# Post-norm attention and FFN block on eight cores: GpSimd computes the roots of the second norm in three parts, and the Walsh-Hadamard butterflies move to the end of each visit

## The chip, the cores and the metric

The kernel runs on the 8 cores of one Trainium2 chip, as one program with different inputs on each. Cores 0 to 3 form one die and take the first sequence, cores 4 to 7 the other and take the second. The time is the device time of the slowest core in microseconds, as the median of several executions. Nothing is exchanged between cores.

## What is computed

Two sequences of 2048 tokens of width 512 go through one layer. Attention is of the ABC kind: 16 heads, keys of 64, values of 128, and 64 memory slots whose weights come from scores `s` by a running log-sum-exp. Then follows a gated FFN whose hidden vector of 2048 goes through a Walsh-Hadamard transform. Both end in a layer norm without weights.

```python
s = clip(x @ Ws, -32, 32);  q, k, v, g = x @ Wq, x @ Wk, x @ Wv, x @ Wg
z = cumlogsumexp(s);  gate = exp(z[t-1] - z[t]);  p = exp(s - z)
ok[t] = q[t] . hk[t],   hk[t] = hk[t-1] * gate + k[t] p[t]
ov[t] = softmax(ok[t]) . hv[t],   hv[t] = hv[t-1] * gate + p[t] v[t]
x1 = layernorm(x + (rmsnorm(ov) * w * silu(g)) @ Wo)
h = silu(x1 @ W1.T) * (x1 @ W3.T)
out = layernorm(x1 + fwht(h) @ W2.T)          # (v + 1e-5) under the root
```

## The kernel before, in words

**Division.** Each core owns 512 tokens (`OWN`), four blocks of 128 (`NC` = 4). What the earlier tokens of its sequence leave behind is computed by the core itself, as sums over 12 blocks of 128 earlier tokens (`NPRE`), which a mask makes empty where they do not come before its own. Products are made in two or three terms of fp32r operands: each operand is split into a high part (a copy to fp32r, on ScalarE) and a low part (the rest, by a subtraction on VectorE or GpSimd), and `split_product` (L56 to L58) multiplies hi by hi, hi by lo and lo by hi into one bank of PSUM.

**Visits** (the first 155 us). The blocks of earlier tokens are gone through in 24 visits (`VISITS`), each for one block and one half of the 1024 score columns. TensorE computes the scores of a later visit (`pre_scores`, 12 matmuls into `bank`), then the sums of this one (`pre_sums`, 12 matmuls into `bk_ab`, `bk_ok` and `bk_ov`), which need the exponentials of the visit in both parts. In a visit VectorE does, in this order:

- one butterfly, where the visit has any (L760, see below)
- the low part of this visit's exponentials (L805, `part_lo`, which `pre_sums` of the visit waits for)
- the clip of the next visit's scores out of PSUM (L787, `clip`)
- the running sum of the exponentials (L813)
- the low parts of the packs of operands that come up (L780, `prefix_low`: blocks of earlier tokens, score weights, own tokens)
- the other butterflies (L760)
- in two of six visits, the low parts of a transformed slice (L824)

Its steps are issued from one list, so each waits behind the one ahead of it.

**Butterflies.** The Hadamard matrix is folded into W2: W2 comes as four slices of 2048 x 128 (`w2t`, 1 MB each, loaded by ScalarE's DMA queue into `proj`), each takes four levels of butterflies on VectorE and a 128-point Hadamard product on TensorE, and goes back to HBM as `w2f`. A level is two operations on 128x1024 (e = 0 the sums, e = 1 the differences), and it reads what both operations of the level before wrote. `levels_of(i)` says which levels stand in visit i: a slice spans six visits (`SLICE_VISITS`), levels 0 to 3 stand in its first four. The first slice starts one visit late: visit 0 has none, visit 1 has level 0, visit 2 level 1, visit 3 levels 2 and 3. The first operation of level 0 waits for the slice to have landed (`slice_in`).

**Attention** (155 to 500 us) runs 16 steps, four groups of heads by four blocks. For 14 of them GpSimd computes the roots of the head norm (`factor_by_power`, L502, L505 and L509: a scale, an addition, and a power of -0.5 on 128x4). The change does not touch it.

**FFN and end.** The FFN goes through 16 hidden blocks (`FB`). From block 10 on (`STAGGERED`) TensorE's last products with W2 are ordered so that token blocks 0 and 1 are finished first, then block 2, then block 3 in two halves of 256 columns (into `bk_t` and `bk_u`). Token blocks are blocks of rows of the output (`rows[:, c, :]`, 128x512). For each, VectorE adds the product to the rows (L1067), takes the statistics (L1069) and aggregates them to mean and variance (L1085, and L1092 for block 3). The roots are made by `root_last`: a scale and add (L1073) and eight steps of a fast inverse root on VectorE (`inverse_root`, L70 to L86), once for blocks 0 to 2 together, with the add of block 3's first half between its steps, and once for block 3. Then `shift` (L1088, minus mean by root) lets ScalarE norm blocks 0 to 2 (L733), VectorE norms block 3 (L1095), and SyncE stores each block when it is normed (L479, 256 KB, one queue over 16 DMA engines), and waits for all four to land.

Of the kernel before, what the change touches and what calls it, by code (L numbers as in the profile page):

```python
# [7 lines left out]
ALU = mybir.AluOpType  # L8
# [10 lines left out]
EPS = 1e-5  # L19
# [5 lines left out]
NC = OWN // P  # L25
# [36 lines left out]
ROOT_STEPS = 1 + 3 + 4  # L62
# [28 lines left out]
NORM_SCALE = ROOT_GAIN ** 2  # L91
# [149 lines left out]
def program(nc, consts, masked, gw, x_pre, x_own, x_tok, ws, wq, wkv, wg, wo, w1, w3, w2t, w2f, out):  # L241
    with ExitStack() as ctx:
        sb = lambda n, s, d=F32: ctx.enter_context(nc.sbuf_tensor(n, s, d))
        ps = lambda n, s: ctx.enter_context(nc.psum_tensor(n, s, F32))
        sem = lambda n: ctx.enter_context(nc.semaphore(n))
# [27 lines left out]
        stats, mv = sb("stats", [P, NC + 1, 6]), sb("mv", [P, NC, 2])  # L273
# [52 lines left out]
        def up_bank(j):  # L326
# [42 lines left out]
                             "h_lo_ready"))  # L369
        y_done, y_added, ln2_stat, ln2_mv, ln2_step, shift_ready, normed2, last_normed, out_stored = (  # L370
            sem(n) for n in ("y_done", "y_added", "ln2_stat", "ln2_mv", "ln2_step", "shift_ready",
                             "normed2", "last_normed", "out_stored"))
# [110 lines left out]
        def _(pool):  # L483
            def split_low(*names):

                for name in names:
                    hi, lo = parts(name)
                    pool.wait_ge(pack_hi_ready, PACK_AT[name] + 1)
                    at = span(name)
                    pool.tensor_tensor(lo[:, at], stage_of(name)[0][:, at], hi[:, at], ALU.subtract).then_inc(pack_ready, 1)  # L490
# [35 lines left out]
            pool.wait_ge(normed, NC)  # L526
            split_low(*PACKS[PACK_AT[AT_TAIL[0]]:])

        @block.scalar
        def _(act):  # L530
# [199 lines left out]

            act.wait_ge(shift_ready, 1)
            for c in range(NC - 1):
                act.activation(rows[:, c, :], rows[:, c, :], ACT.Identity, bias=shift[:, c:c + 1], scale=rstd[:, c:c + 1])\  # L733
                    .then_inc(normed2, 1)

        @block.vector
        def _(dve):
# [53 lines left out]
            for i in range(VISITS):  # L791
                s, hf, c = visit(i)
                sl = i // SLICE_VISITS
                if i == 0:
# [5 lines left out]
                    dve.wait_ge(cst_in, 48)  # L800
                levels = levels_of(i)
                for level, e in levels[:1]:
                    butterfly(sl, level, e)
                dve.wait_ge(pre_hi_ready, i + 1)
# [11 lines left out]
                prefix_low(*AFTER_VISIT.get(i, []))  # L816
                for level, e in levels[1:]:
                    butterfly(sl, level, e)
# [251 lines left out]

            def root_last(some, base, between=lambda: None):
                dve.wait_ge(ln2_mv, some.stop)
                dve.tensor_scalar(var[:, some], mv[:, some, 1], NORM_SCALE, EPS * NORM_SCALE, ALU.mult, ALU.add)\  # L1073
                    .then_inc(ln2_step, 1)
                dve.wait_ge(ln2_step, base + 1)
                inverse_root(dve, var[:, some], rstd[:, some], spare[:, some], ln2_step, base + 1, between)

# [4 lines left out]
            for c in range(NC - 1):  # L1082
                add_last(c)
                dve.wait_ge(ln2_stat, c + 1)
                dve.bn_aggr(mv[:, c, :], stats[:, c, :]).then_inc(ln2_mv, 1)  # L1085
            root_last(slice(0, NC - 1), 0, lambda: add_last(NC - 1, 0))
            dve.wait_ge(ln2_step, 1 + ROOT_STEPS)
            dve.scalar_tensor_tensor(out=shift[:, :], in0=mv[:, 0:NC - 1, 0], scalar=-1.0, in1=rstd[:, 0:NC - 1],  # L1088
                                     op0=ALU.mult, op1=ALU.mult).then_inc(shift_ready, 1)
            add_last(NC - 1, 1)  # L1090
            dve.wait_ge(ln2_stat, NC + 1)
            dve.bn_aggr(mv[:, NC - 1, :], stats[:, NC - 1:, :].rearrange("p a s -> p (a s)")).then_inc(ln2_mv, 1)  # L1092
            root_last(slice(NC - 1, NC), 1 + ROOT_STEPS)
            dve.wait_ge(ln2_step, 2 * (1 + ROOT_STEPS))
            dve.tensor_scalar(rows[:, NC - 1, :], rows[:, NC - 1, :], mv[:, NC - 1, 0:1], rstd[:, NC - 1:NC],  # L1095
# [502 lines left out]
```

## Time and profile before

| | |
|---|---|
| Time, median of 3 (lowest, highest) | 622.98 us (622.69, 623.36) |
| The profiled execution: its own time | 623.48 us |
| its span, slowest core (core 3) | 621.1 us |
| spans of the other cores | 619.6 to 621.0 us |
| TensorE busy | 605.2 us (97%) |
| VectorE busy | 388.2 us (62%) |
| ScalarE busy | 256.8 us (41%) |
| GpSimd busy | 175.3 us (28%) |
| mean DMA rate | 81 GB/s |

The span runs from the first to the last instruction of a core; the time has 2.4 us more around it. A busy share is an average over stages. Every core runs the same instructions, and they start and end at slightly different times, so that the slowest core can be another one once the time of one core changes.

### The profile page before, as it was taken

How to read it: one execution, taken by the hardware profiler on the slowest of the kernel's cores; microseconds unless marked ns; L12 is line 12 of the kernel's file. 1: busy time of each engine (PE TensorE's matmuls, PEld its weight loads, DVE VectorE, ACT ScalarE, POOL GpSimd, SP SyncE). 2: the span in 40 equal slices, each digit the busy share in tenths (PEclk: the TensorE clock that was granted, in tenths of full speed). 3: DMA queues.
4: the chain of work that ended last, by engine and by line, in shares of the span. 5: the costliest groups of instructions: out<-in, count | busy, mean ns of one | idle time of the engine just before them, and what ended most of it. 6: DMA issues, size and time to landing. Idle time of an engine off the chain costs nothing.

```text
span 621.1 us, 8348 instructions; the slowest of 8 cores (619.6 to 621.1 us)
## 1 busy us (share of the span) xinstructions
PE 605.2 (97%) x3236; PEld 507.2 (82%) x3236; DVE 388.2 (62%) x678; ACT 256.8 (41%) x428; POOL 175.3 (28%) x129
## 2 busy tenths in 40 slices
PE   6899999999999999999999999999999999999995
PEld 4688888888888888888888888888887988888884
DVE  4798979797856656466673666726678542333335
ACT  4456634435424332545425365244634342233311
POOL 0000000000100550627515355334842661444300
PEclk8999999999999999999999999999999999999998
DMA  7745342230430330202222021301220432331002
GB/s 222 228 141 168 113 142 84 102 102 1 156 115 1 102 98 4 69 1 68 69 69 69 2 67 35 102 25 43 87 85 6 133 128 74 101 102 35 0 0 69
DMA packets 22134, 50.02 MB, mean 81 GB/s; under 512 B 1744, under 2 KB 10064, under 8 KB 21456
## 3 DMA queue, kind: packets, MB, share of 16 engines
q1 hardware_dynamic: 13264, 41.10, 21.8%
q10 hardware_dynamic: 8832, 8.39, 4.4%
q8 instruction: 26, 0.43, 0.3%
q14 instruction: 12, 0.10, 0.1%
HBM read 44.24 MB, written 5.24 MB: 80 GB/s over the span
## 4 chain that ended last, share of the span: by engine, by line
PE 90%; DVE 4%; DMA 3%; issue 1%; SPq 0%; ACT 0%; DVEq 0%
PE bank L56 14%; PE bank L58 14%; PE bank L57 14%; PE bank L1273 4%; PE bk_ab L56 3%; PE bk_ab L58 3%; PE bk_ab L57 3%; PE bk_ov L1310 2%; PE bk_ok L1440 2%; PE bank L1278 2%; PE bk_ov L56 2%; PE bk_ov L58 2%; PE bk_ov L57 2%; DMA proj<-w2t 2%; PE bk_u L58 2%; PE bk_u L56 2%
## 5 line engine op out<-in xcount | busy, mean ns | idle before, releaser
L490 POOL TENSOR_TENSOR pack_lo<-stage,pack_hi 128x1024 fp32r<-128x1024 f32 x49 | 116.3, 2394 | 313.7 <-ACT pack_hi L540 295.1
L540 ACT ACTIVATE pack_hi<-stage 128x1024 fp32r<-128x1024 f32 x66 | 66.9, 1045 | 31.1 <-PE bk_ov L58 28.8
L56 PE MATMUL bank<-pack_hi,x_hi 128*128 128x512 f32 x124 | 52.6, 424 | 0.0
L58 PE MATMUL bank<-pack_hi,x_lo 128*128 128x512 f32 x124 | 48.9, 395 | 0.0
L57 PE MATMUL bank<-pack_lo,x_hi 128*128 128x512 f32 x124 | 48.6, 392 | 0.0
L56 PE MATMUL bank<-x_hi,pack_hi 128*128 128x512 f32 x116 | 45.5, 392 | 0.0
L58 PE MATMUL bank<-x_hi,pack_lo 128*128 128x512 f32 x116 | 45.2, 390 | 0.0
L57 PE MATMUL bank<-x_lo,pack_hi 128*128 128x512 f32 x116 | 45.1, 389 | 0.0
L760 DVE TENSOR_TENSOR proj<-proj 128x1024 f32<-128x1024 f32 x32 | 39.0, 1222 | 4.5 <-DMA proj<-w2t 3.9
L58 PE MATMUL bank<-ws_hi,pack_lo 128*128 128x512 f32 x88 | 34.3, 389 | 0.0
L56 PE MATMUL bank<-ws_hi,pack_hi 128*128 128x512 f32 x88 | 34.2, 389 | 0.0
L57 PE MATMUL bank<-ws_lo,pack_hi 128*128 128x512 f32 x88 | 34.2, 389 | 0.0
L58 PEld LDWEIGHTS bank<-pack_hi,x_lo 128*128 128x128 f32 x124 | 23.3, 188 | 5.4
L728 ACT ACTIVATE ws_hi<-proj 128x512 fp32r<-128x512 f32 x16 | 10.1, 632 | 41.7 <-DVE proj L1057 41.7
L997 DVE TENSOR_TENSOR sm<-bk_ok,rz 128x256 f32<-128x256 f32 x16 | 6.8, 425 | 32.8 <-PE bk_ok L1440 32.8
L989 DVE TENSOR_TENSOR qkep<-bk_ab,cst 128x256 f32<-128x256 f32 x32 | 12.1, 420 | 24.1 <-PE bk_ab L1411 23.7
L1273 PE MATMUL bank<-pack_hi,oT_hi 128*128 128x512 f32 x64 | 26.6, 415 | 0.0
L57 PEld LDWEIGHTS bank<-pack_lo,x_hi 128*128 128x128 f32 x124 | 23.5, 189 | 3.5
L56 PEld LDWEIGHTS bank<-pack_hi,x_hi 128*128 128x128 f32 x124 | 23.4, 189 | 3.5
L843 DVE RECIPROCAL proj<-proj 128x512 f32<-128x512 f32 x8 | 26.2, 3316 | 0.0
L856 DVE TENSOR_TENSOR hv<-hv,bk_u 64x256 f32<-64x256 f32 x24 | 10.0, 419 | 25.7 <-PE bk_u L58 18.3
L58 PEld LDWEIGHTS bank<-x_hi,pack_lo 128*128 128x128 f32 x116 | 21.8, 188 | 4.6
(328 smaller groups left out, 1627.3 us busy)
## 6 DMA issues: line engine op xcount, KB each, us to landing
stage<-w SPq DMA_DIRECT2D x16, 512.0 KB, 4.0
stage<-wkv SPq DMA_DIRECT2D x12, 512.0 KB, 3.8
stage<-x_pre SPq DMA_DIRECT2D x11, 512.0 KB, 3.8
proj<-w2t ACTq DMA_DIRECT2D x4, 1024.0 KB, 6.7
w2f<-rows ACTq DMA_DIRECT2D x4, 1024.0 KB, 6.0
stage<-wg SPq DMA_DIRECT2D x8, 512.0 KB, 3.5
stage<-wo SPq DMA_DIRECT2D x8, 512.0 KB, 4.3
stage<-w2f SPq DMA_DIRECT2D x8, 512.0 KB, 3.9
```

Of the source, the lines that this page charges most:

```text
L56: pe.matmul(out, a_hi, b_hi, start=(start and n == 0), stop=False)
L57: pe.matmul(out, a_hi, b_lo, start=False, stop=False)
L58: last = pe.matmul(out, a_lo, b_hi, start=False, stop=(stop and n == len(terms) - 1))
L490: pool.tensor_tensor(lo[:, at], stage_of(name)[0][:, at], hi[:, at], ALU.subtract).then_inc(pack_ready, 1)
L540: act.activation(parts(name)[0][:, span(name)], raw[:, span(name)], ACT.Copy).then_inc(pack_hi_ready, 1)
L760: dve.tensor_tensor(dst[:, :, e], src[:, :, 0], src[:, :, 1], ALU.subtract if e else ALU.add)\
L843: dve.reciprocal(zT[:, a, :], zT[:, a, :]).then_inc(inverted, 1)
L989: dve.tensor_tensor(qk[:, e], bk_ab[e][:, 0], mask, ALU.mult).then_inc(qk_ready, 1)
L1273: pe.matmul(out_bank[:, :], oT_hi[:, P * h:P * h + P], part, start=(h == 0 and part is weights[h][0]), stop=False)
L1278: mm = pe.matmul(out_bank[:, :], oT_lo[:, P * h:P * h + P], weights[h][0], start=False, stop=(h == HG - 1))
L1310: mm = pe.matmul(bk_ov[:, 2 * a + e, :], ep[:, e, a, :], v_tok[:, 2 * a + e, :], start=False, stop=(e == 1))
L1440: mm = pe.matmul(bk_ok[:, o:o + M], qk[:, e, a, :], e_tok[:, a, M * e:M * e + M], start=False, stop=(e == 1))
```

## The change

It has two parts, which do not touch each other.

1. **The roots of the second norm.** After its other work, GpSimd makes them in three parts, for blocks 0 and 1, for block 2 and for block 3: each a scale-and-add (variance + 1e-5) and a power of -0.5, on as many columns as the part has blocks. `root_last` and both its inverse roots go. VectorE computes `shift` for blocks 0 and 1 before it adds block 2, and for block 2 after it has added block 3's first half. ScalarE norms a block as soon as its own shift is there: it waits for one shift before blocks 0 and 1 and for the second before block 2. SyncE's stores, and the order of the norms, are unchanged.
2. **The butterflies.** All operations of a visit's levels stand behind its pack splits, where before the first one stood ahead of L805.

```diff
@@ gpsimd, after its last pack split
+
+            for j, some in enumerate((slice(0, 2), slice(2, 3), slice(3, 4))):
+                pool.wait_ge(ln2_mv, some.stop)
+                pool.tensor_scalar(var[:, some], mv[:, some, 1], 1.0, EPS, ALU.mult, ALU.add).then_inc(last_var, 1)
+                pool.wait_ge(last_var, j + 1)
+                pool.tensor_tensor(rstd[:, some], var[:, some], minus_half[:, some], ALU.pow).then_inc(last_rooted, 1)
@@ scalar
-            act.wait_ge(shift_ready, 1)
             for c in range(NC - 1):
+                act.wait_ge(shift_ready, max(c, 1))
                 act.activation(rows[:, c, :], rows[:, c, :], ACT.Identity, bias=shift[:, c:c + 1], scale=rstd[:, c:c + 1])\
                     .then_inc(normed2, 1)
@@ vector, a visit
-                levels = levels_of(i)
-                for level, e in levels[:1]:
-                    butterfly(sl, level, e)
                 dve.wait_ge(pre_hi_ready, i + 1)
...
                 prefix_low(*AFTER_VISIT.get(i, []))
-                for level, e in levels[1:]:
+                for level, e in levels_of(i):
                     butterfly(sl, level, e)
@@ vector, the end
-            def root_last(some, base, between=lambda: None):
-                dve.wait_ge(ln2_mv, some.stop)
-                dve.tensor_scalar(var[:, some], mv[:, some, 1], NORM_SCALE, EPS * NORM_SCALE, ALU.mult, ALU.add)\
-                    .then_inc(ln2_step, 1)
-                dve.wait_ge(ln2_step, base + 1)
-                inverse_root(dve, var[:, some], rstd[:, some], spare[:, some], ln2_step, base + 1, between)
+            def shift_by(some):
+                dve.wait_ge(last_rooted, some.start or 1)
+                dve.scalar_tensor_tensor(out=shift[:, some], in0=mv[:, some, 0], scalar=-1.0, in1=rstd[:, some],
+                                         op0=ALU.mult, op1=ALU.mult).then_inc(shift_ready, 1)
...
                 dve.bn_aggr(mv[:, c, :], stats[:, c, :]).then_inc(ln2_mv, 1)
-            root_last(slice(0, NC - 1), 0, lambda: add_last(NC - 1, 0))
-            dve.wait_ge(ln2_step, 1 + ROOT_STEPS)
-            dve.scalar_tensor_tensor(out=shift[:, :], in0=mv[:, 0:NC - 1, 0], scalar=-1.0, in1=rstd[:, 0:NC - 1],
-                                     op0=ALU.mult, op1=ALU.mult).then_inc(shift_ready, 1)
+                if c == 1:
+                    shift_by(slice(0, 2))
+            add_last(NC - 1, 0)
+            shift_by(slice(2, 3))
             add_last(NC - 1, 1)
             dve.wait_ge(ln2_stat, NC + 1)
             dve.bn_aggr(mv[:, NC - 1, :], stats[:, NC - 1:, :].rearrange("p a s -> p (a s)")).then_inc(ln2_mv, 1)
-            root_last(slice(NC - 1, NC), 1 + ROOT_STEPS)
-            dve.wait_ge(ln2_step, 2 * (1 + ROOT_STEPS))
+            dve.wait_ge(last_rooted, 3)
             dve.tensor_scalar(rows[:, NC - 1, :], rows[:, NC - 1, :], mv[:, NC - 1, 0:1], rstd[:, NC - 1:NC],
                               ALU.subtract, ALU.mult).then_inc(last_normed, 1)
```

VectorE's list in visits 1 and 2 before (`v_tok` and `gate` hold the exponentials in turn, `part_lo` takes their low parts, `proj` holds the slices of W2, so its rows are the butterflies, `qkep` is the running sum):

```order
L760 TENSOR_TENSOR proj<-proj 128x8x128
L805 TENSOR_TENSOR part_lo<-gate,part_hi 128x512
L787 TENSOR_SCALAR v_tok<-bank 128x512
L813 TENSOR_TENSOR qkep<-qkep,gate 128x512
L780 TENSOR_TENSOR pack_lo<-stage,pack_hi 128x1024
L780 TENSOR_TENSOR ws_lo<-stage,ws_hi 128x1024
L760 TENSOR_TENSOR proj<-proj 128x8x128
L760 TENSOR_TENSOR proj<-proj 128x4x256
L805 TENSOR_TENSOR part_lo<-v_tok,part_hi 128x512
```

and the same piece of the changed kernel, whose lines from GpSimd's block on are numbered otherwise (L808 is the split, L766 the butterflies):

```order
L808 TENSOR_TENSOR part_lo<-gate,part_hi 128x512
L793 TENSOR_SCALAR v_tok<-bank 128x512
L816 TENSOR_TENSOR qkep<-qkep,gate 128x512
L786 TENSOR_TENSOR pack_lo<-stage,pack_hi 128x1024
L786 TENSOR_TENSOR ws_lo<-stage,ws_hi 128x1024
L766 TENSOR_TENSOR proj<-proj 128x8x128 x2
L808 TENSOR_TENSOR part_lo<-v_tok,part_hi 128x512
```

Level 0's first operation (128x8x128) has moved from ahead of visit 1's split to behind its pack splits, and level 1's first (128x4x256) from ahead of visit 2's split to behind it. In visit 3 the same move puts four operations between its pack split and the split of visit 4, before three:

```order
L786 TENSOR_TENSOR pack_lo<-stage,pack_hi 128x1024
L766 TENSOR_TENSOR proj<-proj 128x2x512 x2
L766 TENSOR_TENSOR proj<-proj 128x1024 x2
L808 TENSOR_TENSOR part_lo<-v_tok,part_hi 128x512
```

At the end of the program VectorE's list from block 3's second half on was

```order
L1067 TENSOR_TENSOR rows<-rows,bk_u 128x256
L1069 BN_STATS stats<-rows 128x6
L1092 BN_AGGR mv<-stats 128x2
L1073 TENSOR_SCALAR var<-mv 128x1
L70 TENSOR_SCALAR rstd<-var 128x1
L73 TENSOR_TENSOR spare<-rstd 128x1
L75 SCALAR_TENSOR_TENSOR spare<-spare,var 128x1
L77 SCALAR_TENSOR_TENSOR rstd<-spare,rstd 128x1
L80 TENSOR_TENSOR spare<-rstd 128x1
L82 TENSOR_TENSOR spare<-spare,var 128x1
L84 SCALAR_TENSOR_TENSOR spare<-spare 128x1
L86 SCALAR_TENSOR_TENSOR rstd<-spare,rstd 128x1
```

and ends with L1095. Now it is, from block 1's moments on:

```order
L1086 BN_AGGR mv<-stats 128x2
L1076 SCALAR_TENSOR_TENSOR shift<-mv,rstd 128x2
L1070 TENSOR_TENSOR rows<-rows,bk_ok 128x512
L1072 BN_STATS stats<-rows 128x6
L1086 BN_AGGR mv<-stats 128x2
L1070 TENSOR_TENSOR rows<-rows,bk_t 128x256
L1072 BN_STATS stats<-rows 128x6
L1076 SCALAR_TENSOR_TENSOR shift<-mv,rstd 128x1
L1070 TENSOR_TENSOR rows<-rows,bk_u 128x256
L1072 BN_STATS stats<-rows 128x6
L1093 BN_AGGR mv<-stats 128x2
L1095 TENSOR_SCALAR rows<-rows,mv,rstd 128x512
```

with GpSimd's list ending so:

```order
L531 TENSOR_SCALAR var<-mv 128x2
L533 TENSOR_TENSOR rstd<-var,minus_half 128x2
L531 TENSOR_SCALAR var<-mv 128x1
L533 TENSOR_TENSOR rstd<-var,minus_half 128x1
L531 TENSOR_SCALAR var<-mv 128x1
L533 TENSOR_TENSOR rstd<-var,minus_half 128x1
```

Nothing stands between VectorE's last aggregate and its norm any more; the root between them is GpSimd's last pair. TensorE's and SyncE's lists are the same as before.

## Rows read from the trace of the kernel before

**Rows 1.** List of cores: span and mean granted TensorE clock.
```profile
core 3: 621.1 us, clock 0.993
...
core 6: 620.8 us, clock 0.993
```

**Rows 2.** Table of stages, core 3: length, busy time of each engine, clock, DMA.
```profile
50.00:190.00 140.00, 140.00 (x661) 116.22 (x660) 113.42 (x147) 64.12 (x103) 2.60 (x2) 1.00 0.33 106
```

**Rows 3.** Timeline, core 3, VectorE, start: start, us, line, out<-in, idle before.
```profile
21.87 1.23 DVE L760 TENSOR_TENSOR proj<-proj 128x1024 f32<-128x1024 f32 x1 [2.71 <-DMA proj<-w2t]
...
41.87 0.68 DVE L805 TENSOR_TENSOR part_lo<-v_tok,part_hi 128x512 fp32r<-128x512 f32 x1
```

**Rows 4.** Timeline, core 3, TensorE, the first visits.
```profile
22.23 0.39 PE L58 MATMUL bank<-ws_hi,pack_lo 128*128 128x512 f32 x1
23.75 0.50 PE L56 MATMUL bk_ab<-part_hi,pack_hi 128*128 128x512 f32 x1 [1.13 <-DVE part_lo L805]
...
30.22 0.50 PE L56 MATMUL bk_ab<-part_hi,pack_hi 128*128 128x512 f32 x1 [0.73 <-DVE part_lo L805]
...
43.95 0.39 PE L56 MATMUL bk_ab<-part_hi,pack_hi 128*128 128x512 f32 x1
```

**Rows 5.** Timeline, core 6, TensorE and VectorE, visits 1 and 2.
```profile
23.66 0.39 PE L56 MATMUL bk_ab<-part_hi,pack_hi 128*128 128x512 f32 x1
23.86 0.69 DVE L787 TENSOR_SCALAR v_tok<-bank 128x512 f32<-128x512 f32 x1 [1.41 <-PE bank L58]
...
27.34 2.48 DVE L760 TENSOR_TENSOR proj<-proj 128x1024 f32<-128x1024 f32 x2
29.73 0.69 DVE L805 TENSOR_TENSOR part_lo<-v_tok,part_hi 128x512 fp32r<-128x512 f32 x1
...
30.47 0.50 PE L56 MATMUL bk_ab<-part_hi,pack_hi 128*128 128x512 f32 x1 [1.14 <-DVE part_lo L805]
```

**Rows 6.** Timeline, core 3, the end: VectorE, ScalarE, SyncE's queue.
```profile
609.71 0.69 DVE L1067 TENSOR_TENSOR rows<-rows,bk_ok 128x512 f32<-128x512 f32 x1 [2.22 <-PE bk_ok L58]
...
611.15 0.18 DVE L1085 BATCH_NORM_AGGREGATE mv<-stats 128x2 f32<-128x6 f32 x1
...
614.01 2.22 ACT L733 ACTIVATE rows<-rows,shift,rstd 128x512 f32<-128x512 f32 x3 [15.13 <-DVE shift L1088]
614.01 0.42 DVE L1067 TENSOR_TENSOR rows<-rows,bk_u 128x256 f32<-128x256 f32 x1
...
614.85 2.98 SPq L479 DMA_DIRECT2D out<-rows  x4
614.93 0.21 DVE L1092 BATCH_NORM_AGGREGATE mv<-stats 128x2 f32<-128x12 f32 x1
...
616.92 0.55 DVE L1095 TENSOR_SCALAR rows<-rows,mv,rstd 128x512 f32<-128x512 f32 x1
```

**Rows 7.** Timeline, core 6, VectorE's last instruction.
```profile
617.11 0.55 DVE L1095 TENSOR_SCALAR rows<-rows,mv,rstd 128x512 f32<-128x512 f32 x1
```

**Rows 8.** SyncE's last wait on cores 3 and 6; the stores' landings on core 7.
```profile
SPq L242 <- DMA out<-rows: 2.9, 1, 2.9
SPq L242 <- DMA out<-rows: 2.4, 1, 2.4
DMA to landing us min/median/max: 2.5/2.9/3.7
```

**Rows 9.** GpSimd's power by line, core 3: ns min/median/max, first and last start.
```profile
L509 POOL TENSOR_TENSOR factor<-pool_square,minus_half x14: 1006/1007/1019, 190.3 to 451.2; 128x4 f32<-128x4 f32 x14
```

**Rows 10.** Timeline, core 3, an attention step's root: VectorE and GpSimd.
```profile
217.47 0.69 DVE L878 TENSOR_REDUCE ssq<-ow 128x4 f32<-128x512 f32 x1
...
218.25 0.19 POOL L502 TENSOR_SCALAR pool_ssq<-ssq 128x4 f32<-128x4 f32 x1 [7.69 <-DVE ssq L878]
218.52 0.20 POOL L505 TENSOR_TENSOR pool_square<-pool_ssq,row_eps 128x4 f32<-128x4 f32 x1
```

**Rows 11.** Timeline, core 3, ScalarE's first instruction.
```profile
0.73 1.28 ACT L543 ACT_TABLE_LOAD   x1 [0.73 <-PEq L1589]
```

More of the change, by code:

```diff
@@ L369, in program @@
                              "h_lo_ready"))
-        y_done, y_added, ln2_stat, ln2_mv, ln2_step, shift_ready, normed2, last_normed, out_stored = (
-            sem(n) for n in ("y_done", "y_added", "ln2_stat", "ln2_mv", "ln2_step", "shift_ready",
+        last_var, last_rooted, y_done, y_added, ln2_stat, ln2_mv, shift_ready, normed2, last_normed, out_stored = (
+            sem(n) for n in ("last_var", "last_rooted", "y_done", "y_added", "ln2_stat", "ln2_mv", "shift_ready",
                              "normed2", "last_normed", "out_stored"))
```

## The prediction

> **What bounds the kernel now.** I read the list of cores first. The slowest, core 3, spans 621.1 us; core 6 needs 620.8 [rows 1]. Then the table of stages: between 50 and 190 us TensorE is busy for all 140.00 us while VectorE works 113.42 [rows 2]. The matmuls set the time there, and moving VectorE's work pays nothing. The change leaves TensorE's program as it is, so it can pay only where TensorE stands still: in the first 30 us, and behind the last matmul.
>
> In the start, core 3's VectorE waits 2.71 us, from 19.16 to 21.87, for the first slice of the weights that the butterflies work on, because visit 1's first butterfly stands ahead of the split of the exponentials (L805). TensorE's last matmul before the sums of visit 1 starts at 22.23, and at 0.23 us a matmul the sums could start at 22.46. They start at 23.75. A second wait ends at 30.22 [rows 3, 4]. Core 6 got its slice in time and has no first wait, but it has the second: the sums of visit 2 wait 1.14 us for L805 [rows 5].
>
> At the end, core 3 adds the last half block as soon as the last matmul is done (614.01), aggregates its moments (614.93), does nine small steps for one root, and norms at 616.92. That is 1.99 us from aggregate to norm. The norm ends at 617.47 (core 6: 617.66), issuing the store takes 0.35, core 3 waits 2.9 for it to land (core 6: 2.4) and ends 0.4 later [rows 6, 7, 8]. All four stores are issued between 614.85 and 617.83, since ScalarE norms blocks 0 to 2 one after the other from 614.01, and the last store leaves behind three others [rows 6]. The quickest store of the chip, core 7's, landed in 2.5 us from the start of its issue [rows 8].
>
> The profiled execution took 623.48 us for 621.1 of span, 0.5 more than the median of 622.98. I make the sum on its spans and take the gain from the median. About 0.2% (1.25 us) is what a measurement of this kernel can tell from no change.
>
> **The butterflies, step by step.** Nothing is added or removed; each visit's first butterfly goes behind the split, the clip, the sum and the pack splits. In visit 1 VectorE is free for the split at 19.16, long before 22.46, so the first wait goes [rows 3]. What is late next is the split of visit 2. Its chain starts at the clip that follows the scores: on core 6 the clip starts 0.20 after the sums of visit 1 (23.66, 23.86), and the sums of visit 2 start 6.61 after it (30.47). Between them stand a clip, a sum, two pack splits and two butterflies, and after the change still two butterflies. Only a dependent pair becomes an independent one: the pair takes 2.48, while two of 1.23 with the 0.09 overlap of neighbours (29.82 against 29.73) make 2.37, so 0.11 is saved [rows 3, 5]. Core 6 therefore gains 0.11 us, and core 3 starts visit 2 at 22.46 + 0.20 + 6.50 = 29.16 instead of 30.22: 1.06. Core 3 gains most of its first wait and then waits longer at the second.
>
> Cover that I lean on: visit 3 now has four butterflies behind its sums instead of three. On core 3 the split of visit 4 starts at 41.87 and ends at 42.55; TensorE wants it at 43.95, so 1.4 us are spare [rows 3, 4]. After the change it ends 1.06 earlier through the earlier scores and 1.14 later through the extra butterfly, 42.63, and TensorE wants it at 42.89. Some 0.2 is left: I cost it at nothing.
>
> **The roots.** Nine VectorE steps become, on GpSimd, one scale-and-add and one power. Power on 128x4 takes 1.007 us in all 14 cases; a plain two-operand step on 128x4 takes 0.20. VectorE to GpSimd costs 0.09 (218.16 to 218.25), the scale with its gap 0.27 (to 218.52), and the way back, which I have no row for, is taken as 0.09 too [rows 9, 10]. With 0.21 for the aggregate the new chain is 0.66 + p, p being power on one column, which no row shows. If its time is per instruction, p is 1.01; if the 0.81 above a plain step is four times 0.20, p is 0.40. Power done by software per element is the likelier, and I take 0.5, nearer to the second. The chain is then 1.16 instead of 1.99: 0.83 saved (0.32 to 0.93). A rule of the Trainium skill speaks against it: GPSIMD Engine Reference, Performance versus the Vector engine, has GpSimd about twice as slow on an elementwise step with two inputs, and keeps such work on VectorE. By that rule alone, at an equal number of steps, the sum would lose; here nine steps stand against two.
>
> New waits stand on VectorE: it now waits for GpSimd before the shift of blocks 0 and 1, with block 2's add queued behind, and before the shift of block 2, with the last half add queued. Block 2's moments start at 611.15 and are there at 611.33, so its root comes at 611.33 + 0.09 + 0.27 + 1.01 = 612.7 at worst, and VectorE's last add waits for TensorE until 614.01 [rows 6]. Blocks 0 and 1 have their moments at 609.71 - 2.22 = 607.49, where VectorE begins to wait for TensorE, and their root by 608.9 at worst, so that falls into this wait. Both waits cost nothing; if a root took 1.2 more, they would hold the last add.
>
> **The stores.** Blocks 0 and 1 can be normed from about 609 and stored from about 610, 5 us before they are now, block 2 at about 613.8, so the last store meets an empty queue and a quieter chip. I take the quickest landing, 2.5 from the start of the issue, a wait of 2.2 after it. Core 3 saves 2.9 - 2.2 = 0.7 (0 to 0.7), core 6 saves 0.2.
>
> **Sum.** Core 3: 621.1 - 1.06 - 0.83 - 0.7 = 618.5. Core 6: 620.8 - 0.11 - 0.83 - 0.2 = 619.7, now the slowest. The span falls by 621.1 - 619.7 = 1.4, and 622.98 - 1.4 = **621.6 us**.
>
> **Rivals.**
> - *Power costs the same for one column.* For: the 14 rows differ by 13 ns; against: all have one shape. p = 1.01 leaves core 6 at 620.8 - 0.11 - 0.32 - 0.2 = 620.2, a gain of 0.9, 622.1 us. Chance 0.17.
> - *The last stores of eight cores still meet*, and a landing stays at 2.9 after the issue. Core 6 then loses 0.5 rather than saving 0.2, a gain of 0.7: 622.3. For: core 3's and core 6's waits differ, so something outside a core's own norm decides them. Chance 0.08.
> - *The four butterflies of visit 3 make a new wait.* The 0.2 us spare goes, and up to 1.14 - 0.2 = 0.9 comes back on every core; I price half, 0.5, a gain of 0.9: 622.1. Against: VectorE's steps there repeat to 0.01 us. Chance 0.07.
> - *The start counts in full*: in most executions the slowest core is one that waits for the slice. The gain is then 1.06 + 0.83 = 1.9: 621.1. Against: here core 6 follows by 0.3. Chance 0.14.
> - *Slower: GpSimd must fetch its routine each time it changes operation*, having only split packs for 160 us. In the last block it changes twice. The nearest row is ScalarE's table load, 1.28 [rows 11]. With p = 1.01 the chain is 1.67 + 2.56 = 4.23 instead of 1.99, core 6 ends at 620.8 - 0.11 + 2.24 - 0.2 = 622.7, 1.6 above 621.1, and the time is 624.6. It decides from the point at which both fetches together take more than the 0.9 that is left of the gain at that p. Against: subtract, scale, add and power follow each other at 0.27 us in every step [rows 10]. The GPSIMD Engine Reference of the Trainium skill, Instruction dispatch, has some 6 us for the first call of a freshly loaded routine; the trace shows no such gap at a power, also not at its first at 190.3. Chance 0.04.
>
> **How the numbers follow.** The forecast has 0.50. Its own range is 621.2 to 621.9 (p from 0.40 to 0.7, and which of the cores starts late), and 0.40 of the 0.50 lies below 621.73, that is faster by over 0.2%. With the 0.14 of the full start: faster 0.54. The rest of the forecast (0.10) and the first three rivals (0.32) are the same: 0.42. Slower 0.04. The range goes from the full start with the shorter power and some 0.1 of spread (620.9) to nearly the bad ends of p and of the stores at once (622.7): 620.9 to 622.6.
>
> **What would show it.** VectorE's L805 of visit 1 at about 19.1 on every core; one wait of TensorE for it instead of two on core 3, ended near 29.2; none at visit 4. Power on one column at 0.4 to 0.6; aggregate to norm 1.2; two stores issued before 611, the third near 613.8, the last landing within 2.5 to 2.8. The prediction is wrong if power on one column takes over 1.2, if the last landing stays above 3 on the slowest core, or if TensorE idles anew between 35 and 60 us.

## The result and the profile after

The changed kernel takes **621.12 us** (median of 6 runs, 620.36 to 621.35), the kernel before, run beside it, 623.36 us (6 runs, 622.69 to 623.94). The ratio is 0.9964, with a 95% interval of 0.9953 to 0.9975: 2.24 us or 0.36% faster. The forecast was 621.6 us with a range of 620.9 to 622.6, a gain of 1.4. Two later repeats of the changed kernel gave ratios of 0.9970 and 0.9972, which are 1.9 and 1.7 us, so the gain is rather under 2 us than 2.24. A few runs of the experiments were slower on one die; the ratios and mean spans below leave these runs out, the medians of the time hold all runs.

The list of cores of the kernel after, where [rows 1] had 621.1 and 620.8:

```profile
core 0: 617.7 us, clock 1.000
...
core 3: 618.7 us, clock 0.999
core 4: 618.8 us, clock 0.999
core 5: 617.3 us, clock 0.996
core 6: 618.2 us, clock 0.996
```

The slowest core is now core 4. The profiled execution took 621.35 us for a span of 618.8. The table of stages on core 4, 50 to 190 us (the columns of [rows 2]):

```profile
50.00:190.00 140.00, 140.00 (x661) 116.28 (x660) 113.13 (x148) 63.52 (x102) 3.15 (x4) 1.00 0.33 106
```

TensorE is busy for all 140.00 us, as before. Nothing was won or lost there. All of the gain stands in the first 30 us and in the last 7.

**The start.** Timeline of VectorE on core 4 (line numbers of the kernel after: the split of the exponentials is L808, the clip L793, the pack splits L786, the butterflies L766):

```profile
19.64 0.69 DVE L808 TENSOR_TENSOR part_lo<-gate,part_hi 128x512 fp32r<-128x512 f32 x1
23.05 0.69 DVE L793 TENSOR_SCALAR v_tok<-bank 128x512 f32<-128x512 f32 x1 [2.72 <-PE bank L58]
...
26.52 2.35 DVE L766 TENSOR_TENSOR proj<-proj 128x1024 f32<-128x1024 f32 x2
28.79 0.69 DVE L808 TENSOR_TENSOR part_lo<-v_tok,part_hi 128x512 fp32r<-128x512 f32 x1
...
37.65 4.75 DVE L766 TENSOR_TENSOR proj<-proj 128x1024 f32<-128x1024 f32 x4
42.32 0.68 DVE L808 TENSOR_TENSOR part_lo<-v_tok,part_hi 128x512 fp32r<-128x512 f32 x1
```

and of TensorE on the same core, where the sums of visits 1, 2 and 4 begin:

```profile
22.84 0.39 PE L56 MATMUL bk_ab<-part_hi,pack_hi 128*128 128x512 f32 x1
...
29.54 0.50 PE L56 MATMUL bk_ab<-part_hi,pack_hi 128*128 128x512 f32 x1 [0.99 <-DVE part_lo L808]
...
43.27 0.40 PE L56 MATMUL bk_ab<-part_hi,pack_hi 128*128 128x512 f32 x1
```

The split of visit 1 starts at 19.64, where on core 3 of before it started only behind the butterfly of 21.87 [rows 3], and TensorE begins the sums of visit 1 at 22.84 without a wait. Where core 3 of before had 1.13 us of waiting, there is none [rows 4]. The second wait stays: the sums of visit 2 wait 0.99 us for L808. The chain to them is as long as worked out: 22.84 + 0.20 + 6.50 = 29.54. No wait stands at visit 4. Its split ends at 43.00, the sums start at 43.27: 0.27 us are spare.

How early a core reaches its first visit differs by 2 us and more between cores, so two cores are best compared from the sums of visit 0 on. They begin on core 3 of before and on core 4 of after at

```profile
16.88 0.51 PE L56 MATMUL bk_ab<-part_hi,pack_hi 128*128 128x512 f32 x1 [0.46 <-DVE part_lo L805]
...
17.27 0.50 PE L56 MATMUL bk_ab<-part_hi,pack_hi 128*128 128x512 f32 x1
```

From there to the sums of visit 2 core 3 took 30.22 - 16.88 = 13.34 us and core 4 takes 29.54 - 17.27 = 12.27, 1.07 less. The six cores of before on which TensorE did not wait at visit 1 took 12.37 to 12.40, so there the move saves 0.1. In the changed kernel seven cores take 12.26 to 12.28. Core 7 takes 12.60, since a split of the score weights came 0.3 us late there, behind its high part on ScalarE.

**The end.** VectorE and GpSimd on core 4, in order of time:

```profile
607.15 0.69 POOL L533 TENSOR_TENSOR rstd<-var,minus_half 128x2 f32<-128x2 f32 x1
607.88 0.16 DVE L1076 SCALAR_TENSOR_TENSOR shift<-mv,rstd 128x2 f32<-128x2 f32 x1 [1.09 <-POOL rstd L533]
...
609.01 0.69 DVE L1070 TENSOR_TENSOR rows<-rows,bk_ok 128x512 f32<-128x512 f32 x1 [0.97 <-PE bk_ok L58]
...
613.32 0.42 DVE L1070 TENSOR_TENSOR rows<-rows,bk_u 128x256 f32<-128x256 f32 x1 [1.21 <-PE bk_u L58]
...
614.24 0.21 DVE L1093 BATCH_NORM_AGGREGATE mv<-stats 128x2 f32<-128x12 f32 x1
614.53 0.19 POOL L531 TENSOR_SCALAR var<-mv 128x1 f32<-128x1 f32 x1 [2.98 <-DVE mv L1093]
614.81 0.55 POOL L533 TENSOR_TENSOR rstd<-var,minus_half 128x1 f32<-128x1 f32 x1
615.40 0.55 DVE L1095 TENSOR_SCALAR rows<-rows,mv,rstd 128x512 f32<-128x512 f32 x1 [0.95 <-POOL rstd L533]
```

From aggregate to norm it takes 615.40 - 614.24 = 1.16 us, where [rows 6] had 1.99. VectorE now waits 1.09 us for GpSimd before the first shift, but after it still waits 0.97 us for TensorE, so this wait costs nothing; the last add too waits for TensorE, 1.21 us. ScalarE and SyncE's queue on core 4:

```profile
608.08 1.52 ACT L739 ACTIVATE rows<-rows,shift,rstd 128x512 f32<-128x512 f32 x2 [9.90 <-DVE shift L1076]
...
608.92 7.38 SPq L479 DMA_DIRECT2D out<-rows  x4
...
612.14 0.82 ACT L739 ACTIVATE rows<-rows,shift,rstd 128x512 f32<-128x512 f32 x1 [2.54 <-DVE shift L1076]
```

The last wait of SyncE, of core 4 and then of core 5 (total, times, longest):

```profile
SPq L242 <- DMA out<-rows: 2.1, 1, 2.1
...
SPq L242 <- DMA out<-rows: 2.6, 1, 2.6
```

The issues of the four stores now stretch over 7.38 us instead of 2.98 [rows 6]. Five cores wait 2.1 us for the last landing, cores 6 and 7 2.3, core 5 2.6. Before, the eight waited 2.4 to 3.9, 3.26 in the mean; now 2.21.

**How the gain adds up.** On every core the time from the sums of visit 2 to the last norm is nearly a constant: 617.11 - 30.47 = 586.64 on core 6 and 616.92 - 30.22 = 586.70 on core 3 before [rows 4 to 7], 615.40 - 29.54 = 585.86 on core 4 after. That is 0.8 less, the roots. What is left is when a core reaches visit 2 and how long its last store takes from the norm on: 621.1 - 616.92 = 4.2 us on core 3 and 620.8 - 617.11 = 3.7 on core 6 before, 618.8 - 615.40 = 3.4 on core 4 after. Against core 3: 30.22 to 29.54 is 0.68, the roots 0.84, the tail 0.8, in all 2.3. The 0.68 are the 1.07 of the butterflies less 0.39 by which core 4 reached its first visit later, so the 2.3 hold a piece of chance.

### The profile page after: what moved, and what is told of

Read it like the earlier page. It is cut to its first block, busy times and chain, and to the rows that moved or that the text cites. A ratio compares the mean times of both kernels' runs of the same rounds, so it can differ in the third digit from the quotient of the medians.

```text
span 618.8 us, 8337 instructions; the slowest of 8 cores (617.3 to 618.8 us)
## 1 busy us (share of the span) xinstructions
PE 606.2 (98%) x3236; PEld 507.9 (82%) x3236; DVE 384.4 (62%) x661; ACT 257.1 (42%) x428; POOL 177.8 (29%) x135
## 4 chain that ended last, share of the span: by engine, by line
PE 93%; DVE 4%; DMA 1%; issue 1%; ACT 0%; POOLq 0%; SPq 0%; POOL 0%; DVEq 0%
PE bank L56 14%; PE bank L58 14%; PE bank L57 14%; PE bank L1273 4%; PE bk_ab L56 3%; PE bk_ab L57 3%; PE bk_ab L58 3%; PE bk_ov L1310 2%; PE bk_ok L1440 2%; PE bank L1278 2%; PE bk_ov L56 2%; PE bk_ov L58 2%; PE bk_ov L57 2%; PE bk_ok L57 2%; PE bk_u L58 2%; PE bk_ok L56 2%
## 5 line engine op out<-in xcount | busy, mean ns | idle before, releaser
L490 POOL TENSOR_TENSOR pack_lo<-stage,pack_hi 128x1024 fp32r<-128x1024 f32 x49 | 116.3, 2399 | 313.0 <-ACT pack_hi L546 294.5
L766 DVE TENSOR_TENSOR proj<-proj 128x1024 f32<-128x1024 f32 x32 | 37.7, 1219 | 0.0
```

The lines of the kernel that those rows point to most:

```text
L766: dve.tensor_tensor(dst[:, :, e], src[:, :, 0], src[:, :, 1], ALU.subtract if e else ALU.add)\
```

## The experiments

The time is that of the slowest of eight cores, and which one that is varies. Beside the time I therefore give the mean span of all cores over the runs of a kernel: 618.08, 617.96 and 618.06 us in three measurements of the changed kernel, 619.94, 619.63 and 619.60 for the kernel before in the three comparisons of the experiments. Each kernel stands against the kernel before of its own comparison. The same kernel, run as e9, had 619.82 beside 619.60, so a difference of 0.2 in the mean span tells nothing, and one of 0.3 little. Gains in us are worked out from the ratios. A third measure is the tail, the time from the start of a core's last norm to its end, to which the start of the program and the roots add nothing. It is given as the mean of the eight cores of one profiled execution.

| kernel | time, us | ratio to before (95%) | mean span, and before's |
|---|---|---|---|
| e1 butterflies only | 622.79 | 0.9990 (0.9981, 0.9999) | 619.58, 619.94 |
| e2 roots and stores only | 621.45 | 0.9964 (0.9951, 0.9976) | 618.48, 619.94 |
| e3 early stores, roots on VectorE | 623.25 | 0.9989 (0.9978, 1.0) | 619.40, 619.94 |
| e4 last root on GpSimd, late stores | 622.71 | 0.9984 (0.9974, 0.9993) | 619.68, 619.94 |
| e5 first butterfly before the clip | 620.16 | 0.9953 (0.9941, 0.9966) | 616.81, 619.63 |
| e6 score weights one visit later | 620.84 | 0.9965 (0.9953, 0.9977) | 617.55, 619.63 |
| e7 the change again | 621.00 | 0.9970 (0.9960, 0.9981) | 617.96, 619.63 |
| e8 the change, stores held back | 621.29 | 0.9972 (0.9960, 0.9983) | 618.47, 619.63 |
| e9 before again | 623.02 | 1.0003 (0.9993, 1.0012) | 619.82, 619.60 |
| e10 e5 again | 620.04 | 0.9953 (0.9941, 0.9966) | 616.93, 619.60 |
| e11 the change, third time | 621.43 | 0.9972 (0.9961, 0.9983) | 618.06, 619.60 |

**e1: the butterflies alone.** The kernel before, with all butterflies last in a visit:

```diff
-                levels = levels_of(i)
-                for level, e in levels[:1]:
-                    butterfly(sl, level, e)
...
-                for level, e in levels[1:]:
+                for level, e in levels_of(i):
```

> Only the butterflies move; roots and stores stay as before. My theory: a core that has its slice in time saves 0.11 us, one that waits for it saves up to 1.06, so the slowest core saves 0.1 to 0.8: 622.6 to 623.2 beside 623.3 of the kernel before, a ratio of 0.9988 to 0.9998. Each core keeps one wait of TensorE for the split of visit 2, some 1.0 us, and none at visit 4. Rival (the start counts in full, and with it the greater part of the change's gain): ratio 0.9980 to 0.9986. Second rival (butterflies worth nothing): 1.0000.

Measured: 0.9990, 0.6 us with an interval of 0.1 to 1.2; in the mean span 0.36. No core waits at visit 1, each waits 0.95 to 1.01 us at visit 2. The theory holds: the first wait is exchanged for a longer second one, and all eight cores take 12.26 to 12.28 us from the sums of visit 0 to those of visit 2. The interval of the time alone does not shut out the rival.

**e2: the roots and the stores alone.** All of the change except the edit of e1.

> Only the roots go to GpSimd in three parts; the butterflies stay as before. My theory: aggregate to norm 1.16 us instead of 1.99, last landing 2.4 to 2.6 us after the start of its issue instead of 2.7 to 4.2, so 0.83 plus 0.2 to 0.9: gain 1.0 to 1.7, ratio 0.9973 to 0.9984. TensorE shows the waits of the start as before. Rival (the change's gain of 2.2 is mostly a start by chance): gain under 0.8, ratio over 0.9987.

Measured: 0.9964, 2.2 us with an interval of 1.5 to 3.1, more than the expectation gave; 1.46 in the mean span, within it. The chain from aggregate to norm is 1.16 us, and SyncE's last wait 2.1 to 2.4 on all cores. TensorE shows the waits of the start as before, on cores 0 and 4 at visit 1. So the end carries most of the gain, and more than the forecast's 0.83 + 0.2. e1 and e2 add to 1.82 in the mean span, and the whole change shows 1.54 to 1.67 in the two comparisons that measured it this way (e7: 619.63 - 617.96, e11: 619.60 - 618.06). The parts add up within the scatter of 0.3.

**e3: the stores without the shorter root.** VectorE makes the roots as before, but in three parts, and each block is normed and stored as soon as its part is done:

```diff
-            act.wait_ge(shift_ready, 1)
             for c in range(NC - 1):
+                act.wait_ge(shift_ready, max(c, 1))
...
-            root_last(slice(0, NC - 1), 0, lambda: add_last(NC - 1, 0))
...
+                if c == 1:
+                    root_last(slice(0, 2), 0)
+                    shift_by(slice(0, 2), 1)
+            root_last(slice(2, 3), 1 + ROOT_STEPS, lambda: add_last(NC - 1, 0))
+            shift_by(slice(2, 3), 2)
```

> The kernel before, but VectorE itself makes the roots in three parts, and blocks 0 and 1 are normed and stored early; GpSimd does nothing for it, aggregate to norm of block 3 stays at 1.99 us. VectorE has 2.2 us idle between 607.5 and 609.7, and nine steps and a shift take about 2.0, so block 2's add is not held or by under 0.2. My theory: the last store meets an empty queue, the slowest core gains the 0.2 to 0.9 of the landing: ratio 0.9985 to 0.9996. Rival (landing is set by the other cores or the memory, not by the own queue): 1.0000.

Measured: 0.9989, 0.7 us, but the interval reaches 1.0 and the medians differ by only 0.2, so the time alone does not tell it from no gain; 0.54 in the mean span. The chain from aggregate to norm is not shorter, and still the last wait falls to 2.1 or 2.2 us on seven cores and 2.5 on one. The tail is 3.49 us in the mean, against 4.56 and 4.14 in the two profiles of the kernel before and 4.32 in e1. Early stores alone are worth 0.5 us by the mean span and 0.65 to 1.1 by the tails.

**e4: the shorter root without early stores.** Only block 3's root goes to GpSimd:

```diff
+            one = slice(NC - 1, NC)
+            pool.wait_ge(ln2_mv, NC)
+            pool.tensor_scalar(var[:, one], mv[:, one, 1], 1.0, EPS, ALU.mult, ALU.add).then_inc(last_var, 1)
+            pool.wait_ge(last_var, 1)
+            pool.tensor_tensor(rstd[:, one], var[:, one], minus_half[:, one], ALU.pow).then_inc(last_rooted, 1)
...
-            root_last(slice(NC - 1, NC), 1 + ROOT_STEPS)
-            dve.wait_ge(ln2_step, 2 * (1 + ROOT_STEPS))
+            dve.wait_ge(last_rooted, 1)
```

> The kernel before, but GpSimd makes the root of block 3 alone; blocks 0 to 2 keep their common root on VectorE and are stored as late as before. Aggregate to norm 1.16 instead of 1.99, so the last store is issued 0.83 earlier. My theory: it then stands longer behind the three others, whose data end some 1.7 us after its issue now, so only 0.1 to 0.4 of the 0.83 arrives: ratio 0.9993 to 0.9999, and the last wait of SyncE grows to 3.3 or more. Rival (store and root are separate terms that add): the whole 0.8, ratio 0.9987.

Measured: 0.9984, a gain of 1.0 us with an interval of 0.4 to 1.6. That is outside what my theory gave, and the rival is nearer. The profile and the mean span say otherwise. VectorE's end on core 6:

```profile
614.24 0.21 DVE L1100 BATCH_NORM_AGGREGATE mv<-stats 128x2 f32<-128x12 f32 x1
615.39 0.55 DVE L1102 TENSOR_SCALAR rows<-rows,mv,rstd 128x512 f32<-128x512 f32 x1 [0.94 <-POOL rstd L535]
```

The issues of its four stores, from SyncE's queue:

```profile
614.16 2.24 SPq L481 DMA_DIRECT2D out<-rows  x4
```

SyncE's last wait:

```profile
SPq L242 <- DMA out<-rows: 4.0, 1, 4.0
```

The norm comes 0.8 us earlier, but now four stores are issued within 2.24 us instead of 2.98, and core 6 waits 4.0 us for the last. The eight waits are 2.6 to 4.0, 3.25 in the mean, and the mean span gains only 0.26. By the time alone the theory falls, by the mean over the cores it holds. The tail is 4.65 in the mean, 0.1 to 0.5 longer than in the profiles of the kernel before and of e1, so some of the 0.8 is given back, and how much stays open.

**e5 and e10: the second wait.** The changed kernel, with visit 1's first butterfly behind the split, where VectorE otherwise idles 2.7 us for the scores:

```diff
                 dve.tensor_tensor(e_lo[i % 2], e_raw[i % 2], e_hi[i % 2], ALU.subtract).then_inc(pre_lo_ready, 1)
+                levels = levels_of(i)
+                if i == 1:
+                    butterfly(sl, *levels.pop(0))
...
-                for level, e in levels_of(i):
+                for level, e in levels:
```

> In visit 1 the first butterfly of the visit stands right behind the split of e_lo, ahead of the clip of block 2, where VectorE idles about 2.7 us for the scores (it begins each visit-1 clip behind a wait on PE). The rest is the change. Theory: the one wait that is left for e_lo, at visit 2 (0.95 to 1.29 us on every core), is VectorE's own chain clip, X3, WS, two butterflies, split. With one butterfly (1.17) moved into idle time, the wait falls to 0 to 0.3 us on every core, and the kernel gains 0.7 to 1.1 us more than the change: 620.2 +- 0.5, ratio to the kernel before 0.9945 to 0.9955 if the change stands at 0.9964. Rival: the wait at visit 2 is hidden anyway, since another wait behind it (the sums of visit 4, spare 0.27) takes its place; then a wait of 0.5 to 1 us for e_lo shows at a visit from 3 to 5 and the ratio stays at 0.996 to 0.997. Second rival: the slice of the Hadamard weights has not landed on some core when the early butterfly wants it, the clip then comes late, and that core, as the slowest, sets 0.9964 or more.

Measured: 0.9953, against 0.9970 for the changed kernel in the same comparison; mean span 1.15 lower. The two intervals overlap, so both kernels were measured again.

> The kernel with visit 1's first butterfly ahead of the clip, once more. It was 1.06 us under the change in the last comparison (0.9953 against 0.9970, intervals that touch). Theory (the second wait cost 0.95 to 1.0 us on every core): ratio 0.9945 to 0.996 and 0.7 to 1.2 us under the change run beside it. Rival (the 1.06 was scatter): within 0.3 us of the change.

Measured: 0.9953 again, against 0.9972; mean span 1.13 lower. VectorE of e5 on core 6, which sets its end:

```profile
19.50 0.69 DVE L808 TENSOR_TENSOR part_lo<-gate,part_hi 128x512 fp32r<-128x512 f32 x1
21.46 1.22 DVE L766 TENSOR_TENSOR proj<-proj 128x1024 f32<-128x1024 f32 x1 [1.27 <-DMA proj<-w2t]
23.09 0.69 DVE L793 TENSOR_SCALAR v_tok<-bank 128x512 f32<-128x512 f32 x1 [0.40 <-PE bank L58]
...
26.57 1.22 DVE L766 TENSOR_TENSOR proj<-proj 128x1024 f32<-128x1024 f32 x1
27.70 0.68 DVE L808 TENSOR_TENSOR part_lo<-v_tok,part_hi 128x512 fp32r<-128x512 f32 x1
```

and TensorE at the sums of visits 1 and 2:

```profile
22.89 0.39 PE L56 MATMUL bk_ab<-part_hi,pack_hi 128*128 128x512 f32 x1
...
28.44 0.50 PE L56 MATMUL bk_ab<-part_hi,pack_hi 128*128 128x512 f32 x1
```

The slice lands late here, and VectorE waits 1.27 us for it, but at a place where it would idle anyway: the wait of 2.72 us for the scores of the kernel after is cut into 1.27 for the slice, the butterfly, and 0.40. The sums of visit 2 start 5.55 us after those of visit 1, against 6.70 in the kernel after. That is 1.15 us, the same as the mean span shows. No wait for the split is left on any core at visits 1 to 5, and no later wait took the gain back.

The second rival of the expectation came true on one core, though not on the slowest. On core 2 of e5 the slice landed later, VectorE waited 2.32 us for it, and the clip and the pack split behind the butterfly came late for TensorE:

```profile
20.99 1.22 DVE L766 TENSOR_TENSOR proj<-proj 128x1024 f32<-128x1024 f32 x1 [2.32 <-DMA proj<-w2t]
21.06 0.39 PE L56 MATMUL bk_ab<-part_hi,pack_hi 128*128 128x512 f32 x1
...
24.61 0.50 PE L56 MATMUL bank<-ws_hi,pack_hi 128*128 128x512 f32 x1 [0.67 <-DVE pack_lo L786]
...
27.48 0.50 PE L56 MATMUL bk_ab<-part_hi,pack_hi 128*128 128x512 f32 x1
```

There the sums of visit 2 started 6.42 us after those of visit 1 (21.06 to 27.48), so 0.9 of the 1.15 was lost. The core ended at 617.0, below core 6's 617.7, and the time did not show it. In both comparisons this kernel is faster than the kernel before, and by 1.1 us of mean span than the change.

**e6: the same wait, by another load.** The changed kernel, with a pack split of the score weights moved from visit 1 to visit 2:

```diff
-AFTER_VISIT = {0: [("X", 2)], 1: [("X", 3), ("WS", 1, 0)], 2: [("WS", 1, 1)], 9: [("XO", 0)], 10: [("XO", 1)],
+AFTER_VISIT = {0: [("X", 2)], 1: [("X", 3)], 2: [("WS", 1, 0), ("WS", 1, 1)], 9: [("XO", 0)], 10: [("XO", 1)],
```

> The split of the first score weights of the second half stands behind visit 2 and not behind visit 1; the rest is the change. It takes 1.1 us from VectorE's chain from the clip of block 2 to the split of visit 2. Theory: the wait for e_lo at visit 2 falls from 0.95 to 1.29 us to 0 to 0.2 us, as when a butterfly moves: ratio to before 0.9945 to 0.9955. The weights' low half is then some 3 us later, so a wait for it by the scores of block 4 shows if its spare is under that: rival, a new wait of 0.3 to 1 us there and a ratio of 0.9955 to 0.9965.

Measured: 0.9965; mean span 0.41 under the changed kernel. The wait at visit 2 is gone on all cores, none for the weights appears, but one at visit 4 takes part of it back. TensorE on core 0, sums of visits 2 and 4:

```profile
28.93 0.50 PE L56 MATMUL bk_ab<-part_hi,pack_hi 128*128 128x512 f32 x1
...
43.20 0.50 PE L56 MATMUL bk_ab<-part_hi,pack_hi 128*128 128x512 f32 x1 [0.27 <-DVE part_lo L808]
```

On all cores it is 0.27 to 0.38 us. Moving work of 1.14 us behind visit 2 keeps VectorE late until visit 4, since the four butterflies of visit 3 had left only 0.27 us spare; a butterfly moved ahead of the clip of visit 1, as in e5, doesn't. I had looked for the new wait at the scores and not there. The view shows less than TensorE loses: from the sums of visit 2 to those of visit 4 it took 43.20 - 28.93 = 14.27 us, against 43.27 - 29.54 = 13.73 in the kernel after, 0.54 more, and 14.25 to 14.29 on all cores. Of the 1.15 that e5 wins 0.6 is left, near the 0.41 of the mean span.

**e7 and e11: the change again.**

> The change itself, for comparison on this chip. All theories: 0.9964 as before, within 0.0008.

> The change itself, beside the kernel with the early butterfly. All theories: ratio to before 0.996 to 0.9975, the two values so far being 0.9964 and 0.9970.

Measured: 0.9970 and 0.9972. The first measurement, 0.9964, lies within their intervals.

**e8: the stores held back in the change.** The roots stay on GpSimd, but ScalarE waits for the second shift, that of block 2, before it norms block 0:

```diff
             for c in range(NC - 1):
-                act.wait_ge(shift_ready, max(c, 1))
+                act.wait_ge(shift_ready, 2)
```

> The change, but ScalarE norms none of the first three blocks before the shift of the third, so the stores of blocks 0 and 1 are issued some 4 to 5 us later, close before the last. Theory (stores queue behind each other; the early stores carry their part of the gain): the chain from the last block's statistics to its norm stays at 1.16 us, SyncE's last wait grows from 2.1 to 2.3 us to 2.4 to 2.9 us, and the kernel is 0.3 to 0.8 us slower than the change: ratio to before 0.9969 to 0.9977. Rival (the early stores carry nothing, the roots' shorter chain all): the ratio stays at 0.9964, and the last wait within 0.1 us of the change's.

Measured: 0.9972 beside 0.9970, which separates nothing. The mean span is 0.51 longer than the change's, as the theory has it. On core 5, the slowest, ScalarE and the queue:

```profile
612.21 2.23 ACT L739 ACTIVATE rows<-rows,shift,rstd 128x512 f32<-128x512 f32 x3 [13.96 <-DVE shift L1076]
613.05 3.31 SPq L479 DMA_DIRECT2D out<-rows  x4
```

From the start of a store's issue to its landing, on the same core:

```profile
DMA to landing us min/median/max: 3.2/3.7/4.0
```

The waits of the eight cores are 2.2 to 2.9, 2.45 in the mean, against 2.1 on every core in e7. The tail is 3.74 in the mean against 3.43 in e7, 0.3 longer.

In e3, e4 and e8 the stores of all eight cores moved at once. So they show that a last store lands sooner where fewer stores are on their way, but not whether a core's own stores or those of the others hold it up. One core is a hint at the others' stores: core 4 of e1 had its own four stores as close together as in the kernel before, and waited no longer than in the change.

```profile
614.60 2.97 SPq L479 DMA_DIRECT2D out<-rows  x4
...
SPq L242 <- DMA out<-rows: 2.1, 1, 2.1
```

The other seven cores of e1 began to store 0.95 to 2.15 us earlier, each counted from its own first instruction, and waited 2.9 to 3.5 us.

**e9: the kernel before again.**

> The kernel before itself, for a second profile of it. The question is what the last wait for the stores was on the core that sets the end, where the prediction took core 6's 2.4 us as core 6's own. Theory (the wait is drawn anew in each execution while the four stores of a core leave within 3 us): again 2.4 to 4 us on every core, its order over the cores another than before (core 3 2.9, core 6 2.4), and from the start of the last norm to the core's end 3.7 to 5.2 us. Rival (it belongs to the core): core 6 again the shortest, within 0.2 us of 2.4. The time from the sums of visit 2 to the last norm is 586.6 to 586.8 us on every core, against 585.8 to 586.0 in the change.

SyncE's last wait in it, on cores 3 and 6:

```profile
SPq L242 <- DMA out<-rows: 3.0, 1, 3.0
SPq L242 <- DMA out<-rows: 3.6, 1, 3.6
```

Core 6 waited 2.4 us in the first profile [rows 8] and 3.6 in this one; the eight now run from 2.2 to 3.6, where the expectation had 2.4 as the lower end. The rival is out: the wait does not belong to the core. From the start of the last norm to the end the cores took 3.45 to 4.99 us, also with a lower end than expected.

## Why the prediction held, and where it was off

The time lies in the range, and the sign is right. By its steps:

- **Visit 1's wait goes, visit 2's stays:** right, and shown by e1. The start of the sums of visit 2 came out of the formula to 0.01 us, 22.84 + 0.20 + 6.50 = 29.54. Counted from the sums of visit 0, the move saves 1.07 us where TensorE waited 1.13 us at visit 1 and 0.1 where it did not wait, as forecast (1.06 and 0.11). That this wait is VectorE's own chain was only argued; e5 took a butterfly out of the chain and the wait went, with 1.1 us of time.
- **Visit 4 has 0.2 us spare, costed at nothing:** right, 0.27. e6 shows how thin the cover is: 0.54 us lost as soon as 1.14 us more stand ahead. The rival of a new wait at visit 3's butterflies fell.
- **Power on one column takes 0.5:** 0.55. The bound of 1.01, and the rival with it, fell. The other bound, 0.20 and 0.20 a column, does not hold either: the three sizes below give about 0.40 and 0.15. The 0.5 was a choice between the two and not worked out. The chain is 1.16, the term 0.83, as forecast, but by luck to the last digit: the power took 0.05 more, and the way back 0.04 where 0.09 was taken.
- **Both new waits for GpSimd cost nothing:** right. The first is 1.09 us in front of a wait of 0.97 for TensorE; before the shift of block 2 VectorE does not wait.
- **GpSimd fetches its routine at each change of operation:** no. Between aggregate and norm all gaps are under 0.1 us, after 26 us without an instruction on GpSimd too. The Trainium skill's GPSIMD Engine Reference, Instruction dispatch, puts some 6 us on the first call of a freshly loaded routine; no gap of this size shows at any root here.
- **GpSimd is twice as slow on an elementwise step with two inputs** (GPSIMD Engine Reference of the Trainium skill, Performance versus the Vector engine): on large tiles the trace agrees, 2399 ns against 1.22 us for a pack split of 128x1024. It does not decide here, since two steps replace nine.
- **The stores save 0.7 on core 3 and 0.2 on core 6:** this is the term that was mis-sized. I read core 6's wait of 2.4 us as that core's own price and let it set the end. e9 shows that it is drawn anew: 3.6 there the next time. The core that ends last is mostly one with a late start or a long wait, so the stores were worth about what core 3 had, 0.7: e3 gives 0.54 in the mean span, e8 0.51, and the tails 0.65 to 1.1 and 0.3. With 0.6 in place of 0.2 the forecast's gain of 1.4 becomes 1.8; the ratios of the repeats give 1.9 and 1.7, that of the first measurement 2.24. The rival by which the last stores of eight cores still meet and a landing stays at 2.9 fell: the last wait is 2.1 to 2.6 on all cores.
- **The start:** the sum gave 0.11 on core 6, and 0.3 more by the slowest core being another. e1 measured 0.6, and 0.36 in the mean, so the two together were about right. The rival by which the start counts in full would have given the measured 621.1, but for another reason: it needs 1.06 us from the butterflies, and e1 has 0.6, with 1.2 as the upper end of its interval. The time alone does not exclude it; the mean span and the traces speak against it. In three of the five profiles with the first butterfly ahead of the split (before, e2, e3, e4, e9) the slowest core had waited at visit 1, so the rival's condition is often met. But another core mostly ends close behind. As an estimate, taking from every core what it needed over 12.27 us from the sums of visit 0 to those of visit 2 shortens the slowest of the five by 0.1 to 1.2 us, 0.4 in the mean and not 1.06.

What stays open is the last half microsecond between single measurements of the change, how much of the shorter root e4 gives back to its stores, and whether a last store is held up by its own core's stores or by those of the others.

The version to keep is e5: 620.16 and 620.04 us, 0.47% under the kernel before in both comparisons.

## What to carry to other kernels

Where the slowest of several cores sets the time, a wait for a transfer read from one profile is one draw and not a property of the core: take the spread over all cores, or a second profile, before it is let decide a sum. When a wait is exchanged for the next one down the chain, look in which idle time upstream the moved work fits: behind the split and before the clip it took the second wait away too, as long as the slice landed before the scores were there, while a place further down only moved half of the wait two visits on. Work that waits for a transfer carries this wait to its new place, so look at the core with the latest transfer. A last store lands sooner where few other stores are on their way, even where the work that ends last is not shortened.

## What the runs showed of the hardware

- GpSimd's power has a fixed part and a part per column: 0.55 us on 128x1, 0.69 on 128x2, 1.007 on 128x4, which is about 0.40 and 0.15 a column. The row of it by line on core 4:

```profile
L533 POOL TENSOR_TENSOR rstd<-var,minus_half x3: 547/553/695, 607.2 to 614.8; 128x1 f32<-128x1 f32 x2, 128x2 f32<-128x2 f32 x1
```

- The hop from VectorE to GpSimd took 0.08 us (614.24 + 0.21 to 614.53), the way back 0.04 (614.81 + 0.55 to 615.40).
- The four stores of core 4, 256 KB each and spread over 7.38 us, landed 2.5 to 2.7 us after the start of their issue; on core 0 the slowest of the four took 3.7. With all four within 2.24 us, on core 6 of e4, SyncE waited 4.0 us for the last. The Trainium skill, DMA: Bandwidth & Descriptors, Anatomy of one DMA, has for a DMA that GpSimd issues a fixed part of about 2.0 us, most of it until the write is confirmed, and a part that grows with the bytes at 436 GB/s. By these figures an estimate for 256 KB is 2.6 us; the 2.5 to 2.7 us of core 4, whose stores SyncE issues, agree.
